# Query and key terms stacked on chip, without a copy through DRAM, and projected one step later

### What does this kernel compute?

```
q, k, v = heads(layernorm(x) @ Wq + bq), ..., ...        # 16 heads of 16
scores  = where(|i - j| <= half, q k^T / 4, -1e30)       # half <= 60
x       = x + (softmax(scores) v W_o) @ Wfc + bfc
gating  = softmax(layernorm(x) @ Wg + bg)
mixed   = sum over the top 2 of 8: gating_e * (silu((y W1_e + b1_e) * (y W3_e + b3_e)) W2_e + b2_e)
x       = x + mixed @ Wf + bf                            # y = layernorm(x)
```

### What was edited?

The DRAM buffer and stage go. Each stack transfer takes one term of 64 partitions straight from qk_hi or qk_lo to 16 rows of a stacked operand: 12 transfers of 64 KB for each half gk of the heads, where 4 of 192 KB were issued. The projections of batch i+2 (not i+3) run in step i, in rounds 3, 6, 9, 12 and in the order 0, 2, 1, 3, so that query and key of one half come together; only batch 0 is projected ahead of the steps. T moves to rounds 0 and 1, V to 2 and 8, the normalisation of ACT from round 0 to 13. Loads of x and of the weights, stores of the output and of the weights, and the row of maxima go in more and smaller pieces.

```diff
-LEAD_BATCHES = 2
+LEAD_BATCHES = 1
-JOB_SLOTS = {0: ("V", 1, 0), 1: ("V", 1, 1), 2: ("T", 3, 0), 3: ("T", 3, 1), 4: ("D", -1, 0), 5: ("D", -1, 1), 6: ("QK", 3, 0),
-             7: ("R", -2, 0), 9: ("QK", 3, 1), 10: ("G", -1, 0), 11: ("G", -1, 1), 12: ("QK", 3, 2), 13: ("M", 1, 0),
-             14: ("G", -1, 2), 15: ("QK", 3, 3)}
+QK_ORDER = (0, 2, 1, 3)
+QK_SLOTS = (3, 6, 9, 12)
+JOB_SLOTS = {0: ("T", 2, 0), 1: ("T", 2, 1), 2: ("V", 1, 0), 3: ("QK", 2, 0), 4: ("D", -1, 0), 5: ("D", -1, 1), 6: ("QK", 2, 2),
+             7: ("R", -2, 0), 8: ("V", 1, 1), 9: ("QK", 2, 1), 10: ("G", -1, 0), 11: ("G", -1, 1), 12: ("QK", 2, 3), 13: ("M", 1, 0),
+             14: ("G", -1, 2)}
...
-        STACK_DMAS, STAGE_DMAS = 4, 6
-        MROW_DMAS = 4
+        STACK_DMAS = 12
+        MROW_DMAS = 8
...
-                sp.dma_start(xt[b % HELD][:], io["x"][b].rearrange("(t p) d -> p t d", p=P)).then_inc(s_x[b % 2], 16)
-
-            def stage(b, w):
-
-
-                sp.wait_ge(s_qk, 4 * b + 2 * w + 2)
+                for t in range(NT):
+                    sp.dma_start(xt[b % HELD][:, t, :], io["x"][b, P * t:P * t + P, :]).then_inc(s_x[b % HELD], 16)
+
+            def stack(b, gk, w):
+
+
+                dst = (qs, ks)[w][b % 2]
+                wait(sp, s_st, ROUNDS * (b - 2) + NK * gk + NK)
+                sp.wait_ge(s_qk, 4 * b + 2 * gk + w + 1)
                 for term, src in enumerate(((qk_hi, qk_lo, qk_hi), (qk_hi, qk_hi, qk_lo))[w]):
                     for e in range(2):
-                        sp.dma_start(qk_dram[b % 2, w, :, e, term].rearrange("g p s -> p g s"),
-                                     src[Q * e:Q * e + Q, 2 * w:2 * w + 2, :]).then_inc(s_stage[w], 16)
-
-            def stack(b, gk, w):
-
-
-                dst = (qs, ks)[w][b % 2]
-                wait(sp, s_st, ROUNDS * (b - 2) + NK * gk + NK)
-                sp.wait_ge(s_stage[w], 16 * STAGE_DMAS * (b + 1))
-                for e in range(2):
-                    src = qk_dram[b % 2, w, gk, e].rearrange("r (d h s) t -> (r d) h (s t)", d=HD, h=2)
-                    sp.dma_start(dst[Q * e:Q * e + 3 * HD, :, :].rearrange("p (h g s) t -> p g h (s t)", h=2, g=2)[:, gk],
-                                 src).then_inc(s_stack[gk][b % 2], 16)
+                        p0 = Q * e + HD * term
+                        sp.dma_start(dst[p0:p0 + HD, HALF * gk:HALF * gk + HALF, :],
+                                     src[Q * e:Q * e + Q, 2 * w + gk, :]).then_inc(s_stack[gk][b % 2], 16)
...
-                    for half in range(2):
-                        sp.dma_start(qs[b % 2][p0:p0 + 1, HALF * half:HALF * half + HALF, :].rearrange("a g (k q) -> a (g k) q", q=Q),
-                                     m_rows[Q // 2 * e:Q // 2 * e + Q // 2, Q * half:Q * half + Q]).then_inc(s_mrow, 16)
+                    for gk in range(2):
+                        for half in range(2):
+                            pair, row = HALF * gk + 2 * half, Q // 2 * e + 2 * NK * gk
+                            sp.dma_start(qs[b % 2][p0:p0 + 1, pair:pair + 2, :].rearrange("a s (k q) -> a (s k) q", q=Q),
+                                         m_rows[row:row + 2 * NK, Q * half:Q * half + Q]).then_inc(s_mrow, 16)
...
             for i in STEPS:
-                if 2 <= i + 1 < B:
-                    stack(i + 1, 1, 0)
-                    after_round(i, 1)
-                    stack(i + 1, 1, 1)
+                if 1 <= i + 1 < B and i > FIRST_STEP:
+                    for w in range(2):
+                        stack(i + 1, 1, w)
...
-                wait(act, s_qk, 4 * b + k - 3)
-                wait(act, s_stage[k // 2], 16 * STAGE_DMAS * b)
+                wait(act, s_qk, 4 * b + QK_ORDER.index(k) - 3)
+                if b:
+                    act.wait_ge(s_stack[k % 2][(b - 1) % 2], 16 * STACK_DMAS * ((b - 1) // 2 + 1))
...
-                    if exists(i + 3) and n == 0:
+                    if exists(i + 3) and n == 13:
                         norm(i + 3)
...
-                    if exists(i + 3):
-                        if n in (3, 4):
-                            transposed_lo(i + 3, n - 3)
+                    if exists(i + 2):
+                        if n in (1, 2):
+                            transposed_lo(i + 2, n - 1)
...
-                            pr, rows_of = HALF * half + 2 * gk + s, slice(Q * e, Q * e + depth)
+                            pr, rows_of = HALF * gk + 2 * half + s, slice(Q * e, Q * e + depth)
```

More of the change, by code:

```diff
@@ L103, in shared_bank_jobs @@
         order.extend(("T", b, c) for c in range(NC))
-        order.extend(("QK", b, k) for k in range(4))
+        order.extend(("QK", b, k) for k in QK_ORDER)
     for i in range(FIRST_STEP, LAST_STEP + 1):
@@ L539, in build_attention @@
         mag_dram = nc.dram_tensor("mag_dram", [NE, P, N_MATS], F32, kind="Internal").ap()
-        qk_dram = nc.dram_tensor("qk_dram", [2, 2, NC, 2, 3, Q, S], F16, kind="Internal").ap()
-        s_x = [sem(f"s_x{p}") for p in range(2)]
-        s_stage = [sem(f"s_stage{w}") for w in range(2)]
+        s_x = [sem(f"s_x{p}") for p in range(HELD)]
         s_stack = [[sem(f"s_stack{gk}{p}") for p in range(2)] for gk in range(2)]
@@ L574, in load_x @@
                 taken(sp, s_free, "D", b - HELD, 1)
-                sp.dma_start(xt[b % HELD][:], io["x"][b].rearrange("(t p) d -> p t d", p=P)).then_inc(s_x[b % 2], 16)
-            def stage(b, w):
-                sp.wait_ge(s_qk, 4 * b + 2 * w + 2)
-                for term, src in enumerate(((qk_hi, qk_lo, qk_hi), (qk_hi, qk_hi, qk_lo))[w]):
-                    for e in range(2):
-                        sp.dma_start(qk_dram[b % 2, w, :, e, term].rearrange("g p s -> p g s"),
-                                     src[Q * e:Q * e + Q, 2 * w:2 * w + 2, :]).then_inc(s_stage[w], 16)
+                for t in range(NT):
+                    sp.dma_start(xt[b % HELD][:, t, :], io["x"][b, P * t:P * t + P, :]).then_inc(s_x[b % HELD], 16)
             def stack(b, gk, w):
@@ L590, in stack @@
                 wait(sp, s_st, ROUNDS * (b - 2) + NK * gk + NK)
-                sp.wait_ge(s_stage[w], 16 * STAGE_DMAS * (b + 1))
-                for e in range(2):
-                    src = qk_dram[b % 2, w, gk, e].rearrange("r (d h s) t -> (r d) h (s t)", d=HD, h=2)
-                    sp.dma_start(dst[Q * e:Q * e + 3 * HD, :, :].rearrange("p (h g s) t -> p g h (s t)", h=2, g=2)[:, gk],
-                                 src).then_inc(s_stack[gk][b % 2], 16)
+                sp.wait_ge(s_qk, 4 * b + 2 * gk + w + 1)
+                for term, src in enumerate(((qk_hi, qk_lo, qk_hi), (qk_hi, qk_hi, qk_lo))[w]):
+                    for e in range(2):
+                        p0 = Q * e + HD * term
+                        sp.dma_start(dst[p0:p0 + HD, HALF * gk:HALF * gk + HALF, :],
+                                     src[Q * e:Q * e + Q, 2 * w + gk, :]).then_inc(s_stack[gk][b % 2], 16)
             def store_high_weights(e):
-                sp.wait_ge(s_whi, 3 * e + 3)
-                sp.dma_start(io["w_split"][e, 0], w_hi[:].rearrange("p k c -> p (k c)")).then_inc(s_wst, 16)
+                for k in range(N_MATS):
+                    sp.wait_ge(s_whi, 3 * e + k + 1)
+                    sp.dma_start(io["w_split"][e, 0][:, MAT * k:MAT * k + MAT], w_hi[:, k, :]).then_inc(s_wst, 16)
                 sp.dma_start(io["w_mags"][e], w_all[:]).then_inc(s_wst, 16)
             def store_low_weights(e):
-                sp.wait_ge(s_wlo, 3 * e + 3)
-                sp.dma_start(io["w_split"][e, 1], w_lo[:].rearrange("p k c -> p (k c)")).then_inc(s_wst, 16)
+                for k in range(N_MATS):
+                    sp.wait_ge(s_wlo, 3 * e + k + 1)
+                    sp.dma_start(io["w_split"][e, 1][:, MAT * k:MAT * k + MAT], w_lo[:, k, :]).then_inc(s_wst, 16)
             def store_max(b):
@@ L610, in store_max @@
                     p0 = Q * e + 3 * HD
-                    for half in range(2):
-                        sp.dma_start(qs[b % 2][p0:p0 + 1, HALF * half:HALF * half + HALF, :].rearrange("a g (k q) -> a (g k) q", q=Q),
-                                     m_rows[Q // 2 * e:Q // 2 * e + Q // 2, Q * half:Q * half + Q]).then_inc(s_mrow, 16)
+                    for gk in range(2):
[3 more added lines that the diff above has]
+                                         m_rows[row:row + 2 * NK, Q * half:Q * half + Q]).then_inc(s_mrow, 16)
             def store(b):
                 sp.wait_ge(s_xo, b + 1)
[L617 to L625, removed]
-                    for w in range(2):
-                        stack(b, gk, w)
-            for i in STEPS:
-                if 2 <= i + 1 < B:
-                    stack(i + 1, 1, 0)
-                    after_round(i, 1)
-                    stack(i + 1, 1, 1)
+                for t in range(NT):
+                    sp.dma_start(io["out"][b, P * t:P * t + P, :], x2[:, t, :]).then_inc(s_x2st, 16)
+            for b in range(4):
+                load_x(b)
+            for gk in range(2):
```

(95 more changed lines are left out.)

### Where does the old version spend its time?

The page is one execution under the profiler, slowest core; times in us unless marked ns, Lnnn a source line. Parts: engine busy times, 40 slices in busy tenths (PEclk is TensorE's granted clock), DMA queues, the critical chain, the costliest instruction groups (busy, mean ns, idle before and its releaser), DMA issues. The chain is left out here.

```text
span 1540.3 us, 46360 instructions
## 1 busy us (share of the span) xinstructions
PE 1300.0 (84%) x18200; PEld 939.5 (61%) x18200; DVE 953.9 (62%) x2064; ACT 799.3 (52%) x1388; POOL 647.9 (42%) x682
## 2 busy tenths in 40 slices
PE   6667888888888888888888764299999999999996
PEld 5533454554445444544455433288888888888886
DVE  4225668666775686667656544366666666666664
ACT  1344756567446655665554431155555555555554
POOL 2031322436335435353442543344444444444444
PEclk9867999898888988979986665699999999999999
DMA  6465453555544535435454131435455465464343
GB/s 134 156 151 128 124 153 93 162 127 145 164 112 117 167 96 177 125 111 162 110 146 117 44 123 62 127 62 119 73 115 114 67 147 93 68 122 68 58 68 48
DMA packets 218474, 175.33 MB, mean 114 GB/s; under 512 B 126651, under 2 KB 190651, under 8 KB 218315
## 3 DMA queue, kind: packets, MB, share of 16 engines
q1 hardware_dynamic: 160906, 116.61, 29.6%
q0 software_dynamic: 25728, 33.78, 12.0%
q10 hardware_dynamic: 31680, 22.70, 5.4%
HBM read 66.32 MB, written 89.40 MB: 101 GB/s over the span
## 5 line engine op out<-in xcount | busy, mean ns | idle before, releaser
L973 DVE TENSOR_REDUCE mx<-p_max 128x4 f32<-128x736 f32 (+1 forms) x256 | 219.1, 856 | 216.8 <-PE p_max L1244 166.9
L807 ACT ACTIVATE probs<-p_exp,unscale 128x736 f32<-128x736 f32 (+1 forms) x256 | 210.2, 821 | 224.9 <-PE p_exp L1244 169.3
L1487 PE MATMUL p_h<-xt_parts,w_hi 128*128 128x256 f16 x1824 | 273.7, 273 | 1.7 <-DVE xt_parts L1575 1.7
L1579 DVE SCALAR_TENSOR_TENSOR t<-p_h,b,t 128x256 f32<-128x256 f32 x272 | 130.8, 483 | 159.3 <-ACT t L1526 147.9
L1624 POOL DMA_INDIRECT out<-yw,tokens x136 | 211.6, 1556 | 28.3 <-POOL tick L1623 18.5
L1526 ACT ACTIVATE t<-p_h,b,undo 128x256 f32<-128x256 f32 x272 | 148.7, 558 | 90.9 <-PE p_h L1487 79.4
L1623 POOL TENSOR_TENSOR tick<-tick 128x1 f32<-128x1 f32 x136 | 83.0, 611 | 265.8 <-ACT yw L1543 265.8
L1487 PEld LDWEIGHTS p_h<-xt_parts,w_hi 128*128 128x128 f16 x1824 | 178.3, 98 | 22.8 <-DVE t L1579 2.0
L1487 PE MATMUL p_h<-xt_parts,w_lo 128*128 128x256 f16 x912 | 174.2, 273 | 0.0
L1275 PE MATMUL p_out<-probs,v 64*32 64x184 f32 (+1 forms) x4096 | 153.4, 351 | 6.0 <-issue 3.1
L1237 PE MATMUL p_max<-mask,ident_bf 64*64 64x368 bf16 (+1 forms) x1024 | 95.9, 359 | 65.8 <-DVE mx L973 54.1
(11 more groups left out here) (240 smaller groups left out, 2707.2 us busy)
## 6 DMA issues: line engine op xcount, KB each, us to landing
qk_dram<-qk_hi SPq DMA_DIRECT2D x128, 128.0 KB, 2.9
qs<-qk_dram SPq DMA_DIRECT2D x64, 192.0 KB, 6.0
ks<-qk_dram SPq DMA_DIRECT2D x64, 192.0 KB, 7.0
x_in<-in_x SPq DMA_DIRECT2D x16, 512.0 KB, 4.4
qk_dram<-qk_lo SPq DMA_DIRECT2D x64, 128.0 KB, 2.7
w_mat<-in_W ACTq DMA_DIRECT2D x16, 512.0 KB, 5.2
out<-x_sb SPq DMA_DIRECT2D x16, 512.0 KB
w_split<-w_first_hi SPq DMA_DIRECT2D x8, 768.0 KB
```

The source lines that it names most:

```text
L807: nc.scalar.activation(probs[r % 3][:, :, 0:hi - lo].rearrange("p (e s) w -> p e s w", e=2), p_exp[:, :, 0:2 * WIN].rearrange("p e (s w) - ...
L973: nc.vector.tensor_reduce(out=maxes, in_=p_max[:, :, 0:2 * WIN].rearrange("p e (s w) -> p e s w", s=2)[:, :, :, 0:hi - lo], axis=AX.X, op= ...
L1487: last = nc.tensor.matmul(p_h[:, m % KC, k, :], w[e][a][:, k, HID * c + P * m:HID * c + P * m + P], xt[:, x, c, :], start=(n == 0 and c == ...
L1579: nc.vector.scalar_tensor_tensor(t3[m // 2][:, m % 2, :], p_h[:, m % KC, 1, :], kept["b13"][:, 1, e, m:m + 1], t1[m][:], ALU.add, ALU.mult ...
```

### How fast was the old version?

| what | value |
|---|---|
| median of 3 runs | 1553.51 us (1544.15 to 1555.36) |
| profiled execution, and its span | 1542.09 us, 1540.3 us |
| busy, share of span: PE, DVE, ACT, POOL | 84%, 62%, 52%, 42% |
| mean granted clock of PE | 0.89 of full speed |
| 222 to 284 us: PE, DVE, ACT, POOL busy | 52.88, 45.63, 41.75, 25.39 us of 62 |
| qk_dram<-qk_hi, SP, x128 | 128.0 KB, 2.9 us from issue to landing |
| qs<-qk_dram, SP, x64 | 192.0 KB, 6.0 us to landing |
| ks<-qk_dram, SP, x64 | 192.0 KB, 7.0 us to landing |

### What happened to the run time?

The edit cost 2.0% of the run time.

The changed kernel took 1576.51 us (median of 10 runs, 1569.45 to 1585.99), the kernel before 1545.50 us beside it (10 runs): a ratio of 1.0199, with a 95% interval of 1.0162 to 1.0235, or 31 us more. The profiled execution after took 1579.98 us.

What follows compares the result with a forecast made beforehand. PE was taken to set the time in the attention, with short waits for DVE and ACT. The terms -8 + 9 + 22 - 15 gave 8 us slower, 1560 us, with 1525 to 1592 us holding it 8 times in 10.

Steps and rivals of the forecast that it cites:

- The traffic of query and key is on no path: Attention steps: PE waits for no query or key transfer, so halving the traffic saves nothing by itself.
- One batch less ahead of the steps, 8 us: Ahead of the steps: one batch leaves the path; first scores at about 97 us instead of 105.1, 8 us earlier.
- Its projections come back in step 13, 9 us: Step 13, which had none: projections and transposes return, 7.3 and 1.9 us of PE, about 9 us if PE-bound.
- The row of maxima gets later, 22 us of new waits: Start of each step: PE waits 1 to 2 us more for the row, some 22 us over 15 steps.
- The normalisation that leaves round 0 gives back 1 us a step, 15 us: Round 0: ACT's normalisation leaving it gives back about 1 us a step, 15 us in the sum.

### Why the prediction missed the size

The forecast was 8 us slower, and the kernel got 31 us slower, 2.0%. Some two thirds of it, about 20 us, have one cause that the runs show. At the end of each step ACT copies the maxima of the next batch, and SP writes them as a row into a stacked operand, which the next step's first scores need. The change put ACT's normalisation (2.07 us) ahead of that copy, in a round (13 of 16) in which ACT also works on the expert weights, and doubled the issues of the row, from four to eight (2.9 to 5.6 us in the steps read). The two lie one behind the other on the way to the next step, and the normalisation holds up the exponentials too: round 13 went from 2.62 to 4.58 us. With the normalisation moved to round 5 and the first eight rounds waiting for only four of the eight pieces, the changed kernel came down from 1573.8 to 1553.8 us on one chip, from 1.0198 to 1.0066 of the kernel before. With both costs put on the kernel before, and nothing else changed, that went up to 1.0177; with four extra activations of 2.07 us in round 13 alone only to 1.0025. That 1.0177 comes so near the 1.0198 of the whole change is partly chance: in steps 0 to 12 the two costs brought 18.8 us on the kernel before, while the whole change brought 35.0 us there and saved 10.5 us ahead of these steps.

Point by point:

- "The traffic of query and key is on no path": right for the steps. 25 MB less were moved, and PE had waited for none of these transfers before.
- "One batch less ahead of the steps, 8 us": right. The first scores came at 95.2 us instead of 105.1 us, a gain of 10 us.
- "Its projections come back in step 13, 9 us": about right. That step took 57.9 us and, in a second trace, 55.3 us, where it had taken 48.0 us.
- "The row of maxima gets later, 22 us of new waits": the waits came, and the size was near; 33.3 us were measured, 30.2 us in the second trace. But the waits are not added to the time as they stand. With the row waited for in two parts the waits fell to 2.5 us and the time hardly at all (1.0189); with the maxima copied ahead of the normalisation as well, none was left among the first ten and the time fell by only 9 us (1.0138). Round 13 was still held up by the normalisation, and PE, with 1.1 us less idle time in a step, was busy 0.8 us longer.
- "The normalisation that leaves round 0 gives back 1 us a step, 15 us": this is the step that failed. It was priced where it left and not where it went. Round 0 got 0.5 us shorter, and had lost half of the values' work as well; round 13 went from 2.62 to 4.58 us, 2 us a step. With that one call in round 5 the ratio was 1.0054, where the changed kernel had 1.020 on another chip. So in this kernel, whose row is late as well, the term has the other sign. Together with the 22 us of the row it had been put at 7 us, and the two came to about 20 us (1573.8 us with both, 1553.8 us with neither).
- Not in the sum at all: what happened to PE's clock. For the same matmuls PE was busy 26 us longer in steps 0 to 12 (19 us in the second trace), at a mean granted clock of 0.84 and not 0.89; the time at 1.2 GHz went from 11.1 to 17.3 us a step (15.8 in the second trace). In the step that was read, the clock fell at 316.3 us: a 64x368 mask matmul took 0.35 us at 312.8 us, and 0.52 us at 316.8 us. PE was at the end of the gate work (16 matmuls of 8 columns in the trace) and had been idle for only 0.44 us in that round. So the standstill for the row, 3.66 us up to 323.5 us, came after the fall; through it the clock stayed low, until 329.9 us. In the kernel before the clock fell in the same place, at 319.4 us, but a projection followed, and it was back at 322.8 us. The Trainium skill says in "TensorE: Matmul & The Clock Gate", section "HAM oscillation — how this bites in real kernels", that a wait that compute does not cover lets the clock fall, so that the next piece starts slow. This step does not show the fall that way, since the fall came ahead of the wait; the piece behind the wait did start slow (a 64x248 mask matmul took 0.42 us, where the kernel before had 0.28 us in this place). And for the kernel as a whole the wait does not decide: with the waits for the row gone (the row in two parts, the maxima copied first), the low time stayed at 17.3 us.

What stays open: the last 0.66%, about 9 to 10 us. With the normalisation in round 5 and the row waited for in two parts PE was idle less than in the kernel before (94 and 100 us in steps 0 to 12), but busy 561 and not 543 us; steps 13 to 15 took 9.9 us more, and 15.6 us were saved ahead of step 0. The low time of a step was still 15.6 us, 9.6 of it in rounds 14 to 1, where the kernel before had 3.4 us and the kernel before with both costs 6.9 us. That the new order of rounds, which left round 15 without a projection, keeps the clock low there is likely, and no run isolates it: with the last projection back in round 15 those rounds had 7.6 us of low time, but the whole step 19.1 us, and the kernel got slower (1.0276). Nor were the direct transfers, or the smaller pieces of the loads and stores, tried without that order, and the eight issues were not put on the kernel before without the activations, so that the share of each alone is not known. The run with the normalisation alone in round 5 was on another chip than the one with both costs gone, and the changed kernel was not timed on it; their ratios, 1.0054 and 1.0066, can't be told apart, so what the row still costs once the normalisation is out of the way was not settled.

### What carries over to other kernels?

When a change moves a piece of work from one slot to another, price the slot that it goes to: list what that engine already has there, and what waits behind it. A delay that costs next to nothing alone (1.0025 here) can cost much together with a second one in the same chain (1.0177), so test them alone and together, on both kernels. A large sum in the list of waits is not a price: taking 33 us of waits away gave 9 us back, while other waits and the engine's busy time grew. Look at busy time at each clock level beside the waits; here most of the loss in the steps was the same work done more slowly. Cutting a transfer into pieces is paid in issue time on the queue's engine, which counts where the transfer is the last link before compute.

### What did the runs show of the hardware?

An issue on SP took about 0.6 us whether it moved a term of 64 KB (two in 1.23 us), a block of 192 KB (two in 1.22 us) or 16 rows of 128 bytes of the maxima (median 0.59 us). So the eight small pieces of a row took 5.1 us where four took 2.8 (medians of the 16 rows). "DMA: Bandwidth & Descriptors" of the Trainium skill says, in the section "Bandwidth", that transfers under 64 KB are dominated by their descriptors. That sentence stands with bandwidths of loads from HBM that GpSimd issued, which no run here measures; what is seen here is the cost of small pieces on SP as the issuing engine.

PE's granted clock fell at the end of a step in both kernels: in rounds 13 to 15 it went from 2.4 to 1.2 GHz in 10 of the steps 1 to 12 of the kernel before and in all 12 of the changed one, all but two times from 0.4 us ahead of the end of the gate work (small matmuls of 8 columns) to 3.1 us behind it. What differed is how much low time followed: in rounds 14 to 1 it was 3.4 us a step before, with a projection in round 15, and 11.6 us after, with none.

The same kernel before took 1545 us on two of the chips and 1557 us on a third, more than some of the effects here, so that only ratios of one chip can be set side by side closely.
